# Statistics of two row tiles ahead of four low weight parts, in the prologue of an attention and feed-forward kernel

**Profile.** How to read it: one execution, slowest core, us unless ns; L and a number is a source line. 1 busy time by engine, 2 the same in 40 slices (tenths; PEclk the granted TensorE clock), 3 DMA queues, 4 the chain that set the end, 5 groups by cost and what they waited for, 6 DMA issues and landing times.

```text
span 819.0 us, 13300 instructions
## 1 busy us (share of the span) xinstructions
PE 808.8 (99%) x4206; PEld 690.0 (84%) x4206; DVE 632.4 (77%) x1211; ACT 346.6 (42%) x699; POOL 180.8 (22%) x194
## 2 busy tenths in 40 slices
PE   8999999999999999999999999999999999999998
PEld 6788888887888988899888988889888898888986
DVE  7965776889768887787977879778896788968644
ACT  5675333453335343354424445144451543425432
POOL 3379003665022020220203102120021300222000
PEclk9999999999999999999999999999999999999999
DMA  8397627594128752288323882347813577135621
GB/s 286 104 316 244 225 76 271 180 315 166 52 84 251 243 169 82 91 254 251 117 102 91 261 274 66 102 127 251 273 41 116 165 239 249 46 108 174 189 82 52
DMA packets 81447, 139.01 MB, mean 170 GB/s; under 512 B 10240, under 2 KB 19584, under 8 KB 81408
## 3 DMA queue, kind: packets, MB, share of 16 engines
q1 hardware_dynamic: 81408, 138.56, 52.3%
HBM read 116.47 MB, written 22.05 MB: 169 GB/s over the span
## 4 chain that ended last, share of the span: by engine, by line
PE 86%; DVE 5%; DMA 5%; issue 1%; POOL 1%; SPq 1%; ACT 0%; DVEq 0%; POOLq 0%; ACTq 0%
PE bank L1745 10%; PE bank L1744 10%; PE bank L1732 9%; PE bank L1733 9%; PE bank L1592 9%; PE bank L1591 9%; PE bank L1590 9%; PE bank L1647 5%; PE bank L1648 5%; PE bank L1649 5%; DMA kvb<-row_scales 3%; PE bank L1790 2%; PE bank L1791 2%; PE bank L1778 2%; PE bank L1779 2%
## 5 line engine op out<-in xcount | busy, mean ns | idle before, releaser
L1745 PE MATMUL bank<-down_ring,hid_lo 128*128 128x512 f32 x384 | 151.3, 394 | 0.0
L1744 PE MATMUL bank<-down_ring,hid_hi 128*128 128x512 f32 x384 | 150.4, 392 | 0.0
L885 ACT ACTIVATE snap<-bank,uscale_c 128x256 f32<-128x256 f32 x144 | 68.5, 475 | 95.0 <-PE bank L1733 94.5
L1732 PE MATMUL bank<-sz_hi,up_ring 128*128 128x256 f32 x384 | 99.4, 285 | 2.6 <-DVE full L1167 2.5
L843 ACT ACTIVATE junk<-kvb 128x512 bf16<-128x512 f32 x64 | 40.2, 628 | 141.5 <-DVE kvb L1130 111.7
L1733 PE MATMUL bank<-sz_lo,up_ring 128*128 128x256 f32 x384 | 98.3, 283 | 0.0
L1167 DVE SCALAR_TENSOR_TENSOR full<-bank,uscale_c,snap 128x256 f32<-128x256 f32 x144 | 68.8, 481 | 34.2 <-ACT snap L885 17.7
L1745 PEld LDWEIGHTS bank<-down_ring,hid_lo 128*128 128x128 f32 x384 | 72.6, 189 | 11.4
L1744 PEld LDWEIGHTS bank<-down_ring,hid_hi 128*128 128x128 f32 x384 | 72.5, 189 | 10.6
L1732 PEld LDWEIGHTS bank<-sz_hi,up_ring 128*128 128x128 f32 x384 | 72.9, 190 | 10.0 <-DVE full L1167 5.9
L1198 DVE SCALAR_TENSOR_TENSOR hid_lo<-full,hid_hi 128x512 fp32r<-128x512 f32 x96 | 66.1, 720 | 17.1 <-ACT hid_hi L908 17.1
(11 more groups left out here) (224 smaller groups left out, 1993.0 us busy)
## 6 DMA issues: line engine op xcount, KB each, us to landing
up_ring<-up_store SPq DMA_DIRECT2D x150, 256.0 KB, 3.0
down_ring<-down_store SPq DMA_DIRECT2D x96, 256.0 KB, 2.9
res<-in_x SPq DMA_DIRECT2D x8, 1024.0 KB, 5.3
out<-res SPq DMA_DIRECT2D x32, 256.0 KB, 2.0
xz<-in_x_cols SPq DMA_DIRECT2D x28, 256.0 KB, 4.0
xz<-in_x SPq DMA_DIRECT2D x24, 256.0 KB, 3.9
up_ring<-up_store SPq DMA_DIRECT2D x48, 128.0 KB, 3.2
xz<-in_up SPq DMA_DIRECT2D x16, 256.0 KB, 3.4
```

Source lines behind the costliest of these rows:

```text
L885: nc.scalar.activation(snap[:, i - 1, :], X, ACT.Copy, scale=uscale_c[:, c:c + 1]).then_inc(snapped, 1)
L1732: mm(region, sign, hi, start=(p in (1, 5, 2) and k == 0), stop=False, skip_group_check=True)
L1744: mm(banks[r][:], hid_hi[:, c % HID_SLOTS, s], sign, start=(c == 0), stop=False)
L1745: last = mm(banks[r][:], hid_lo[:, c % HID_SLOTS, s], sign, start=False, stop=(c == H - 1))
```

**Starting point.**

| what | before |
|---|---|
| device time, median of 3 | 822.34 us |
| profiled execution: its time / its span | 820.75 us / 819.0 us |
| granted TensorE clock | 1.0 (full) in the span, all 40 slices at 9 tenths or more |
| TensorE, VectorE, ScalarE, GpSimd busy | 99%, 77%, 42%, 22% |
| chain that ended last, by engine | PE 86%, DVE 5%, DMA 5% |
| TensorE idle before the transposes of tiles 2 and 3 | 1.72 us, ending at 22.30 us |
| TensorE starts the values of tile 0 | 16.71 us, next steps at 17.39, 18.07, 18.75 |
| the product of the ones and the beta values | 19.45 to 20.58 us |
| moved by DMA in the first slice (20.5 us) | mean 286 GB/s, DMA busy 8 tenths |

**Computes.**

```python
xn = _layernorm(x, axis=-1)              # x: (8, 512, 512), f32
# attention part, on a second normalisation of xn with gamma and beta
Xn = _layernorm(xn, gamma, beta)
Q, K, V = jnp.split(Xn @ W_in + b_in, 3, axis=-1)
K, V = _rotary(K, 256), _rotary(V, 256)
A = 0.5 * jnp.sum(_cos_sim(K) * _cos_sim(V), axis=-2) + 0.5
attn = (A[:, None, :] * Q) @ W_out + b_out + xn
# feed-forward part, with the signs of its weights
hidden = relu((xn @ sign(up).T) * up_scale)
ffn = (hidden @ sign(down).T) * down_scale * output_scale
out = x + attn + ffn
```

**Modification.** The call that takes the statistics and moments of row tiles 2 and 3 stands ahead of the four low value pieces in VectorE's program, where it stood behind them. The scales and the normalising of these tiles stay behind the pieces. Nothing else differs.

```diff
@@ -1559,9 +1559,9 @@
             transposed_lo(1, banks[5])
             piece(2)
             piece(3)
+            first_stats((2, 3))
             for n in range(K, 2 * K):
                 piece(n)
-            first_stats((2, 3))
             scales(0, 2, slice(2, R))
             normalise(2)
             normalise(3)
```

**Forecast.** The prediction took TensorE to be bound by VectorE where the change acts. The saved wait for the roots and a third stall, -0.27 + 1.2 = +0.9 us, gave 823.2 us, range 822.0 to 824.4.

**After the run.** The kernel needs nearly the same time, 0.21% more.

| what | before | after |
|---|---|---|
| median of 22 executions each | 821.88 us | 823.40 us |
| lowest to highest | 819.6 to 823.15 us | 821.17 to 827.62 us |
| ratio after to before, 95% interval | | 1.0021 (1.0012 to 1.0030) |
| profiled execution: time / span | 820.75 / 819.0 us | 822.53 / 820.8 us |
| mean granted TensorE clock | 1.000 | 0.998 |

A forecast was written before the change was run, and what follows sets the result against it.

The forecast's parts named there:

- TensorE waits for VectorE here: Up to the transposes of tiles 2 and 3: TensorE idles 1.72 us until tile 2 is normalised; the end moves about as much.
- The wait for the roots: VectorE's 0.27 us wait for ScalarE's roots: moments end well before the last pieces, so it goes, -0.27 us.
- a third stall: VectorE beside GpSimd's three adds: all meet moment operations or pieces, giving one more stall of 1.1 to 1.3 us.
- The four steps of the values of tile 0: TensorE's value steps, released one by one by later pieces, and the beta product behind them: they add nothing more.
- Tiles 2 and 3 have landed by 13.0 us: Loads ahead of the statistics: twelve large loads, 3.1 MB, take 11 us at the mean 286 GB/s of the first slice.
- The strongest way to a slower kernel: Tiles 2 and 3 land later, VectorE waits about a microsecond before the pieces, all three stalls stay: 824.3 us.
- a loss over 0.2%: Whole kernel slower by over 0.2%: 15%, beside 82% for within 0.2% and 3% for faster by over 0.2%.
- The total: Whole kernel: -0.27 + 1.2 = +0.9 us, forecast 823.2 us, with the transposes beginning near 23.2 us.

**Why the prediction's total came out right and one step failed.**

The main cause of the measured loss of 1.7 us (ratio 1.0021, 1.0012 to 1.0030): with statistics and moments in front of them and GpSimd's adds beside them, the first low value piece was done only at 19.14 us, TensorE stood idle for 2.58 us in one piece, and behind it the granted clock fell to 0.51 for 3.3 us. With ten matmuls put into that idle time the clock stayed at 1.0, the transposes of tiles 2 and 3 came 1.5 to 1.6 us sooner, and the median was 822.31 us where the changed kernel took 823.87 us on the same chip (in an earlier set 823.02 us beside 822.46 of the kernel before). Of the 2.43 us by which the transposes were late in the profiled execution, 0.87 us are left with the clock held up; the rest is the clock. The fall did not come every time: in 15 of 22 executions of the changed kernel the mean granted clock was 0.997 or 0.998 (median 824.07 us), in 7 it was 1.000 (median 822.23 us). An estimate from these numbers, 0.87 us plus 15/22 of 1.56 us, gives 1.9 us, near the measured 1.7.

- *TensorE waits for VectorE here and carries a delay of the transposes to the end.* Right for the first sequence: 91.35 us from the transposes to its first output addition, against 91.44 before. At the end of the kernel the executions scatter by more than the delay (5.5 us).
- *The wait for the roots goes, -0.27 us.* Right: the reciprocal follows the last piece without idle time.
- *All three of GpSimd's adds now hold up VectorE, where one ran beside the statistics for nothing; a third stall of 1.1 to 1.3 us.* Right in number, a little too large in size. The three stretched operations lost 1.12, 0.97 and 1.07 us (1.29 and 1.14 us against 0.17, 2.48 against 1.41), 3.16 in all, where two had lost some 2.2 us: the third is worth 1.0 us. With the adds cut to 8 columns all stretches vanished in both orders, and both orders then reached the transposes at the same point, 10.47 and 10.48 us behind the first transposed tile. Tile 2 was ready 0.66 us later than before, against the predicted 0.9. The forecast tied the stalls to operations with two inputs from on-chip memory; two of the three fell on operations with one input.
- *The four steps of the values of tile 0, released by later pieces, and the beta product behind them end at about the same time, so they add nothing more.* Here the prediction failed: it put nothing for these steps, and the transposes behind them started 1.8 us after tile 2 was normalised (24.55 against 22.73 us). Two stalls fell on the moments ahead of the pieces and the third on the first value piece itself, so that TensorE's wait came in one stretch ahead of the values of tile 0, and a lower clock behind such a stretch was not weighed. At full clock this step would have been nearly right: from the first value matmul to the transposes 3.69 us, which put the transposes at 23.14 us in the kernel with the ten matmuls, 0.2 us behind the normalised tile. At the lower clock the same matmuls took 5.28 us, and the transposes started at 24.55 us, not near 23.2.
- *Tiles 2 and 3 have landed by 13.0 us.* Right: the statistics started at 12.82 us in the changed kernel without idle time.
- *The strongest way to a slower kernel was a late landing of these tiles.* It did not come; the slower side came through the clock, which the prediction never priced. That is why a loss over 0.2% was given 15%, while the measured ratio lies at 1.0021, just beyond that line.
- *The total.* 823.2 us was forecast and 823.40 measured, but that is in part luck: the kernel before had a median of 821.88 us in the later executions, not 822.34, so the loss was 1.7 us (1.0 to 2.5) where 0.9 was reckoned. What the forecast left out, 1.6 us of clock in most executions, shows in the traces of the first 26 us.

**What to carry to other kernels.**

When work moves ahead of something that another engine waits for, look at whether that engine's waits join into one: here TensorE's waits of 0.16, 0.72 and 1.21 us left its clock at full speed, while one of 2.6 us cost another 1.6 us in most executions, since the clock fell behind it. An operation that can run beside another engine's work for nothing (here the statistics beside an add) is a resource; moving it away from there turns that work into a stall of its neighbour. Before moving an operation ahead of a consumer's input, write down when the consumer wants that input: here it was 16.5 us, the piece could be there at 15.9 without the adds, and was there at 19.14 with them.

**What the runs showed of the hardware.**

The fall of the clock came about a microsecond after TensorE had resumed, not in the idle time: in two profiled executions of the changed kernel the matmul spacing went from 0.23 to 0.43 us near 20.6 and 20.1 us, with work resumed at 19.3, and went back near 23.8 and 23.3 us. In the profiled executions no fall followed idle times of 1.72 us (the kernel before) or 0.16, 0.72 and 1.21 us (only the two statistics moved ahead, the moments left behind the pieces). Nor is 2.6 us of idle time enough every time: by the mean granted clock, 10 of 34 executions of the changed kernel went without the fall.

Operations with a single input were held up too: TENSOR_SCALAR on two elements took 1.29 and 1.14 us beside GpSimd's adds, while the prediction expected this of operations with two on-chip inputs alone; BATCH_NORM_STATS2 ran at full speed beside an add (1.27 us for two, 1.28 without one). The Trainium skill, page "SBUF — State Buffer", section "Who interferes with whom", says that VectorE and GpSimd share one pair of ports, that an instruction of VectorE in a mode that uses both pairs contends with GpSimd, that whoever issues first gets the shared pair for the whole instruction, and that tensor_scalar can enter such a mode. The trace agrees, though it does not show the mode: the second of the two ends at 17.21 us, GpSimd's first two adds at 17.18, and with the adds cut to 8 columns the two took 0.21 and 0.17 us.
